# The update table's keys, sums and places made in eight groups during the first heads

**Profile.** One profiled execution on the slowest core, in us unless ns is written; L12 is line 12 of the kernel. 1 busy time (PEld: TensorE's weight loads), 2 busy tenths in 40 slices (PEclk: granted clock), 3 DMA queues, 4 the chain that ended last, 5 costly groups with the idle time before them and its releaser, 6 DMA issues.

```text
span 1140.7 us, 19534 instructions
## 1 busy us (share of the span) xinstructions
PE 1022.8 (90%) x6600; PEld 853.6 (75%) x6600; DVE 763.4 (67%) x1691; ACT 607.8 (53%) x1733; POOL 471.9 (41%) x411
## 2 busy tenths in 40 slices
PE   3877988989989988988889999998999999999997
PEld 2856877877877777777777787876778888787786
DVE  3685777867876786777778676767544544445787
ACT  2143887886776666667667678867111211113332
POOL 2052362352473374365455444324223233206664
PEclk9778999999998999899899999978999999999999
DMA  8101251332231112114112102627544454448998
GB/s 274 51 1 56 89 79 75 111 75 74 58 39 22 39 36 44 39 21 58 39 21 40 40 1 20 241 95 240 170 159 161 157 161 161 157 141 282 384 402 287
DMA packets 66429, 131.24 MB, mean 115 GB/s; under 512 B 13944, under 2 KB 23352, under 8 KB 65624
## 3 DMA queue, kind: packets, MB, share of 16 engines
q1 hardware_dynamic: 48752, 93.68, 25.6%
q0 software_dynamic: 17584, 36.33, 11.6%
HBM read 76.67 MB, written 53.31 MB: 114 GB/s over the span
## 4 chain that ended last, share of the span: by engine, by line
PE 47%; DVE 21%; ACT 16%; DMA 8%; issue 6%; POOL 1%; SPq 0%; DVEq 0%; POOLq 0%; ACTq 0%
PE O L832 6%; DMA out<-FO 5%; ACT PT L1106 5%; PE sg L1017 4%; PE work L707 4%; PE work L724 4%; PE sg L1016 4%; PE sg L1018 4%; ACT GT L1117 4%; DVE PT L1395 4%; PE cb L707 4%; DVE NM L1376 3%; PE work L725 3%; PE work L726 3%; ACT CTS L1125 2%
## 5 line engine op out<-in xcount | busy, mean ns | idle before, releaser
L1106 ACT ACTIVATE PT<-sg,NM 128x512 f32<-128x512 f32 (+3 forms) x256 | 135.6, 540 | 164.3 <-DVE NM L1376 163.2
L832 PE MATMUL O<-V,CTS 128*128 128x64 f32 x1280 | 173.2, 276 | 0.0
L832 PEld LDWEIGHTS O<-V,CTS 128*128 128x128 f32 x1280 | 166.0, 198 | 2.5
L1395 DVE SCALAR_TENSOR_TENSOR PT<-GT,RR,PT 128x512 f32<-128x512 f32 (+3 forms) x256 | 163.0, 657 | 2.3
L618 POOL TENSOR_SCALAR KG<-KRX,onehot 24x512 fp32r<-24x512 f32 x64 | 111.5, 1743 | 95.6 <-PE sg L810 95.1
L688 POOL DMA_INDIRECT XG<-xn_d,TLI x72 | 72.5, 1007 | 173.7 <-PE work L707 80.6
L1117 ACT ACTIVATE GT<-sg,NMG 128x512 f32<-128x512 f32 (+3 forms) x256 | 137.2, 550 | 6.5 <-PE sg L810 6.2
L1376 DVE TENSOR_REDUCE NM<-sg 128x1 f32<-128x512 f32 (+3 forms) x256 | 115.7, 472 | 28.7 <-PE sg L795 26.8
L601 POOL TENSOR_TENSOR rstd<-veps,mhalf 128x1 f32<-128x1 f32 x32 | 24.1, 752 | 226.8 <-DVE veps L1284 226.8
L707 PE MATMUL cb<-ident,PT 128*128 128x128 f32 x640 | 107.4, 284 | 8.6 <-DVE PT L1395 8.3
L793 PE MATMUL sg<-K,QT 128*128 128x512 f32 (+3 forms) x256 | 104.0, 406 | 9.9 <-ACT PT L1106 7.4
(11 more groups left out here) (247 smaller groups left out, 2559.6 us busy)
## 6 DMA issues: line engine op xcount, KB each, us to landing
y_d<-YG SPq DMA_DIRECT2D x72, 256.0 KB, 2.0
xn_d<-XN SPq DMA_DIRECT2D x32, 256.0 KB, 2.0
upd_d<-DP SPq DMA_DIRECT2D x16, 512.0 KB, 2.6
DP<-upd_d SPq DMA_DIRECT2D x4, 2048.0 KB, 10.6
FX<-in_L_attn_x SPq DMA_DIRECT2D x32, 256.0 KB, 8.2
out<-FO SPq DMA_DIRECT2D x32, 256.0 KB, 7.5
X<-in_L_attn_x SPq DMA_DIRECT2D x28, 256.0 KB, 3.0
ao_d<-DP SPq DMA_DIRECT2D x14, 512.0 KB, 8.7
```

What stands on the lines that cost most here:

```text
L832: last = pe.matmul(O[:, i, :], CTS[:, g % 2, o:o + P], V[:, n % 3, j, h // REP, :], start=j == 0, stop=j == i)
L1106: act.activation(PT[g % 2][:, OFF[i]:OFF[i] + w], SG[bank][:, at_:at_ + w], ACT.Exp, bias=NM[:, g % 2, i:i + 1], accum_out=LS[:, g % 2, 0, ...
L1395: dve.scalar_tensor_tensor(PT[g % 2][:, cols], GT[:, g % 2, cols], RR[:, g % 2, i:i + 1], PT[g % 2][:, cols], ALU.mult, ALU.add).then_inc( ...
```

**Starting point.**

| | us |
|---|---|
| median of 3 runs | 1138.54 |
| lowest, highest | 1133.18, 1146.86 |
| the profiled execution's own time | 1142.77 |
| its span in the trace | 1140.7 |
| TensorE busy in the span | 1022.8 |
| VectorE busy | 763.4 |
| ScalarE busy | 607.8 |
| GpSimd busy | 471.9 |

**Reference program.**

```python
xn = layernorm(x)
# attention: q, k, v from xn, rotated; per head two softmaxes, one of the causal
# scores, one of a rank-one "geo" product; out = (1 - s) * softmax(scores) @ v + s * softmax(geo) @ v
s = attention(xn, Wq, Wk, Wv, head_scales) @ Wo
# experts
logits = clip(xt @ gate_w.T, -50, 50)
top_w, top_idx = top_k(logits, 2);  rw = softmax(top_w)
deltas = softmax(expert_atom_weights) @ atoms                # 8 x 4096
weighted = deltas * sigmoid(importance)                      # 8 x 4096
rows, cols = mask_idx // 512, mask_idx % 512                 # 4096 places, some of them equal
vals = einsum('tk,tks->ts', rw, weighted[top_idx])
contrib = segment_sum((xt[:, cols] * vals).T, rows)          # an update of the 512 x 512 matrix
g = silu(xt @ W.T + contrib.T)
out = x + s * g
```

**Change tried.** The comparison of keys, the blocks of update values, the sums, the test for an earlier equal key and the places are made for 4 groups of 128 updates at a time, in steps 0 to 7 (VectorE's comparison) and 1 to 8 (TensorE's sums and VectorE's taking of them). The keys are read back from DRAM in eight parts of 512 into two buffers, not as one row of 4096. The sigmoid, the update values and the parts of the index are made in steps -3 and -2. The spreads go from steps 0 to 15 to steps 8 to 23, the scatters from steps 17 to 48 to steps 24 to 55. The steps before head 0 are three and not six; batch 1's x tiles are dealt to steps -2, -1, 0 and 1, and the shared matrix's transposes go from the beginning to step -2. Normalised tiles 2 and 3 have buffers of their own, and tiles 0 and 1 wait for no store. At the beginning, loads and projections are put in another order, and the transposes of `importance` and the products with `atoms` come after the four tiles' projections.

```diff
-FIRST = -6
+FIRST = -3
+UPS = 8
@@ tile_at
+        if g == r + NI - 1 + i:
+            return NI + i
         n = batch_at(g, r + 2 * i)
-        if n is not None:
+        if n is not None and n > 1:
@@ SyncE
-            sp.wait_ge(keys_out, 16)
-            sp.dma_start(idx_row, key_d.rearrange("(a s) -> a s", a=1).broadcast_to((P, NS))).then_inc(keys_in, 16)
+            def load_keys(u):
+                sp.dma_start(KEYR[u % 2], key_d[u * NI * P:(u + 1) * NI * P].rearrange("(a s) -> a s", a=1)
+                             .broadcast_to((P, NI * P))).then_inc(keys_in[u % 2], 16)
...
+            sp.wait_ge(keys_out, 16)
+            sp.wait_ge(pre["dve"], DVE_WEIGHTS)
+            load_keys(0)
+            load_keys(1)
...
+                if 0 <= g < UPS - 2:
+                    sp.wait_ge(equal_made, g + 1)
+                    load_keys(g + 2)
@@ TensorE
+            def update_sums(u):
+                name = ("up", u)
+                pe.wait_ge(block_made, 2 * (u + 1))
+                work_wait(pe, work_free, name)
+                dst = wbank(name)
+                for j in range(NI):
+                    for a in range(3):
+                        pe.matmul(dst[:, j * E * J4:(j + 1) * E * J4], EQ[:, j * P:(j + 1) * P], UPG[:, j, a, :],
+                                  start=a == 0, stop=a == 2)
+                for j in range(NI):
+                    last = pe.matmul(dst[:, NI * E * J4 + j:NI * E * J4 + j + 1], EQB[:, j * P:(j + 1) * P],
+                                     ones_row[:, 0:1], start=True, stop=True)
+                last.then_inc(wsem(name, work_full), 1)
...
+                if 1 <= g <= UPS:
+                    update_sums(g - 1)
...
+                if g == -2:
+                    weight_columns()
...
             transpose_x(0)
+            pe.wait_ge(pre["dve"], DVE_WXQ)
+            project_q(0)
             transpose_x(1)
             pe.wait_ge(pre["dve"], DVE_WEIGHTS)
+            project_rest(0)
+            project_q(1)
+            transpose_x(2)
+            project_rest(1)
+            project_q(2)
+            transpose_x(3)
+            project_rest(2)
+            project_q(3)
+            project_rest(3)
...
-            pe.wait_ge(pre["dve"], DVE_VALUES)
-            for n in range(NSC):
-                m, o = n // (NSC // 2), n % (NSC // 2) * E * J4
-                for a in range(3):
-                    last = pe.matmul(SG[m][:, o:o + E * J4], EQ[:, n * P:(n + 1) * P], UPX[:, n, a, :],
-                                     start=a == 0, stop=a == 2)
-            last.then_inc(pre["pe"], 1)
-            project_q(3)
-            project_rest(3)
-
-            pe.wait_ge(pre["dve"], DVE_EARLIER)
-            pe.wait_ge(fills, FILLS)
-            for n in range(NSC):
-                last = pe.matmul(SG[1][:, n:n + 1], EQB[:, n * P:(n + 1) * P], ones_row[:, 0:1], start=True, stop=True)
-            last.then_inc(pre["pe"], 1)
@@ VectorE
             def normalise(t):
                 dve.wait_ge(rstd_made, t + 1)
-                dve.wait_ge(xn_out[t % 2], 16 * (t // 2 + 1))
-                dve.tensor_scalar(XN[t % 2][:], x_tile(t), mv[t % 2][:, 0:1], rstd[t % 2][:, 0:1],
+                if t >= NI:
+                    dve.wait_ge(xn_out[t % 2], 16 * (t // 2 - 1))
+                dve.tensor_scalar(xn_tile(t), x_tile(t), mv[t % 2][:, 0:1], rstd[t % 2][:, 0:1],
                                   ALU.subtract, ALU.mult).then_inc(xn_made, 1)
...
+                if 1 <= g <= UPS:
+                    take_sums(g - 1)
...
+                if g == FIRST:
+                    update_values()
+                if g == FIRST + 1:
+                    update_parts()
+                if 0 <= g < UPS:
+                    equal_keys(g)
...
+            def equal_keys(u):
+                at_ = slice(u * NI, (u + 1) * NI)
+                eq = EQ.rearrange("p (n s) -> p n s", n=NI)
+                dve.wait_ge(keys_in[u % 2], 16 * (u // 2 + 1))
+                dve.tensor_tensor(eq, KEYR[u % 2].rearrange("p (n s) -> p n s", n=NI),
+                                  keyc[:, at_].unsqueeze(2).broadcast_to((P, NI, P)), op=ALU.is_equal).then_inc(equal_made, 1)
+                dve.tensor_tensor(UPG.rearrange("p n a (e j) -> p n (a e) j", j=J4),
+                                  UPR[:, at_, :, :].rearrange("p n a e -> p n (a e)").unsqueeze(3)
+                                  .broadcast_to((P, NI, 3 * E, J4)),
+                                  OH4[:, at_, :].unsqueeze(2).broadcast_to((P, NI, 3 * E, J4)), op=ALU.mult).then_inc(block_made, 1)
+                dve.wait_ge(equal_made, u + 1)
+                dve.tensor_tensor(EQB.rearrange("p (n s) -> p n s", n=NI), eq,
+                                  before[:].unsqueeze(1).broadcast_to((P, NI, P)), op=ALU.mult).then_inc(block_made, 1)
+
+            def take_sums(u):
+                name, at_ = ("up", u), slice(u * NI, (u + 1) * NI)
+                work_wait(dve, work_full, name)
+                dve.tensor_copy(UPDX[:, at_, :].rearrange("p n w -> p (n w)"), wbank(name)[:, 0:NI * E * J4])
+                dve.scalar_tensor_tensor(fcol[:, 3, at_], wbank(name)[:, NI * E * J4:NI * E * J4 + NI], 1.0, fcol[:, 2, at_],
+                                         ALU.min, ALU.mult).then_inc(wsem(name, work_free), 1)
+                work_emptied(dve, name)
+                dve.tensor_tensor(fcol[:, 1, at_], fcol[:, 0, at_], fcol[:, 3, at_], op=ALU.add).then_inc(sum_taken, 1)
+                dve.wait_ge(sum_taken, u + 1)
+                dve.tensor_copy(DSTI[:, at_], fcol[:, 1, at_]).then_inc(up_made, 1)
```

More of the change, by code:

```diff
@@ L79, in _step_uses @@
     if t is not None:
-        uses += [("xt", t), ("pa", t)]
+        uses += [("xt", t)]
+    if 1 <= g <= UPS:
+        uses += [("up", g - 1)]
+    if t is not None:
+        uses += [("pa", t)]
     t = tile_at(g, R_PB)
@@ L86, in _step_uses @@
         uses += [("mm", n)]
+    if g == -2:
+        uses += [("w", k) for k in range(NC)]
     return uses
@@ L91, in route_at @@
     return g // H if g >= 0 and g % H == 1 else None
-USES = [("xt", 0), ("xt", 1), ("pa", 0), ("pb", 0), ("xt", 2), ("pa", 1), ("pb", 1), ("xt", 3), ("pa", 2), ("pb", 2),
-        ("pa", 3), ("pb", 3)] + [("w", k) for k in range(NC)] \
+USES = [("xt", 0), ("pa", 0), ("xt", 1), ("pb", 0), ("pa", 1), ("xt", 2), ("pb", 1), ("pa", 2), ("xt", 3), ("pb", 2),
+        ("pa", 3), ("pb", 3)] \
     + [("tk", 0), ("tq", 0), ("kh", 0, 0), ("kl", 0, 0), ("mm", 0), ("kh", 0, 1), ("kl", 0, 1), ("qt", 0), ("qt", 1)]
@@ L160, in build @@
         DPv = DP[:].rearrange("p (c b e j) -> p c b e j", c=NC, e=E, j=J4)
[L161 to L165, removed]
+        at_sb = DP[0:A, NS:2 * NS]
+        imp_sb = DP[A:A + E, NS:2 * NS]
+        WF = DP[:, 2 * NS:2 * NS + NC * C].rearrange("p (k c) -> p k c", k=NC)
         SIG = DP[:, 3 * NS:3 * NS + NSC * E]
-        WQ = DP[:, NS + NS // 2:2 * NS].rearrange("p (k n) -> p k n", k=NC)
+        UPG = DP[:, 3 * NS + NSC * E:3 * NS + NSC * E + NI * 3 * E * J4 // 2].bitcast(BF16) \
+            .rearrange("p (n a w) -> p n a w", n=NI, a=3)
+        WQ = DP[:, 3 * NS + 512:3 * NS + 512 + NC * QC].rearrange("p (k n) -> p k n", k=NC)
+        KEYR = [DP[:, 4 * NS - 1024 + 512 * k:4 * NS - 512 + 512 * k].bitcast(I32) for k in range(2)]
         WKV = DP[:, 4 * NS - NC * 2 * KC:4 * NS].rearrange("p (k n) -> p k n", k=NC)
@@ L208, in build @@
         keyc = pb("keyc", [P, NSC], I32)
-        gw = pb("gw", [E, C])
+        gwq = pb("gwq", [P, C])
+        gw = gwq[0:E, :]
+        EQ = gwq[:, 0:C // 2].bitcast(BF16)
+        EQB = gwq[:, C // 2:C].bitcast(BF16)
         X = [pb(f"X{k}", [P, C]) for k in range(2)]
@@ L315, in x_arrived, with xn_tile @@
                 eng.wait_ge(x_in[t % 2], 16 if t < 2 else 16 * (t // 2 - 1))
-        WF = GT[:].rearrange("p a n -> p (a n)")[:, 0:NC * C].rearrange("p (k c) -> p k c", k=NC)
         zsrc = CTS[:].rearrange("p a n -> p (a n)")[:, 0:(E * CT + E) * 2]
-        UPX = CTS[:].rearrange("p a n -> p (a n)")[:, 1024:1024 + NSC * 3 * E * J4 // 2].bitcast(BF16) \
-            .rearrange("p (n a w) -> p n a w", n=NSC, a=3)
+        XNS = [GT[:].rearrange("p a n -> p (a n)")[:, k * C:(k + 1) * C] for k in range(2)]
+        def xn_tile(t):
+            return XNS[t - 2] if t in (2, 3) else XN[t % 2][:]
         TB = [work[0], work[1], CB[0], CB[1]]
@@ L386, in build @@
         keys_out = sem("keys_out")
-        keys_in = sem("keys_in")
+        keys_in = [sem(f"keys_in{k}") for k in range(2)]
+        wkv_in = sem("wkv_in")
+        xns_out = [sem(f"xns_out{k}") for k in range(2)]
+        equal_made = sem("equal_made")
+        block_made = sem("block_made")
+        sum_taken = sem("sum_taken")
+        up_made = sem("up_made")
+        hs_made = sem("hs_made")
         spread_made = sem("spread_made")
@@ L603, in scatter @@
             def scatter(c):
-                pool.wait_ge(scattered, 16 * c) if c > 0 else pool.wait_ge(spread_out, 16 * SPREADS)
```

(93 more changed lines are left out.)

135 lines of the change are left out of this document (50 added, 85 removed).

**Outcome.** The edit cost 0.7% of the run time.

The changed kernel takes 1150.05 us (median of 14 runs, 1140.54 to 1155.76) against 1143.53 us for the kernel before on the same chip (14 runs, 1131.59 to 1151.28). The ratio is 1.007, with a 95% interval of 1.004 to 1.010: it is a little slower, by about 8 us by that ratio and 6.5 us by the two medians. The forecast was 1129 us.

What follows compares the result with a forecast made beforehand. The prediction took a chain of waits to bound the first 86 us, with no engine full, and TensorE nearly full in heads 0 to 7. 1138.5 - 18.8 + 6.4 + 3 = 1129 us, range 1114 to 1143 us.

Steps and rivals of the forecast that it cites:

- The beginning: First 86 us: store wait, update table's blocks and masked equality leave the chain, 18.8 us off; first scores near 67 us.
- the cost of what moved: Heads 0 to 7 pay for the moved work: 6.4 us on TensorE and 3 us showing on VectorE.
- TensorE's sums: Heads 0 to 7: 8 groups of 16 small matmuls at 50 ns each, paid in full, 6.4 us.
- VectorE's group work: Heads 0 to 7: about 8 us with the comparison of keys, VectorE busy 31.86 of 40 us; 3 us shows.
- The dealing of the tiles: One x tile's projections move past head 0; claimed neutral in the sum.
- strongest way to slower: Sums' round trip through DMA, VectorE, TensorE and two PSUM banks: 3.5 us stalls in eight heads, 28 us, about 1148 us.

**Why the prediction was wrong.**

The forecast was 1129 us, and the kernel took 1150 us, 0.7% slower than before and not 1% faster. Its sum had one gain and two costs.

The beginning: the forecast took 18.8 us off the chain (a wait of 13.12 us for a tile's store, and VectorE's 3.4 and 2.3 us on the update table) and set the first scores near 67 us. The wait and the two operations did leave the chain (of the wait's 13.12 us, 7.4 us had been VectorE standing still ahead of the third tile). The first scores start at 62.4 us instead of 85.9, and head 0 at 83.9 instead of 111.6. But only part of that was gain: 174 matmuls had left the beginning, and TensorE's idle time there fell by 9.9 us (36.6 to 26.7). With the x tiles dealt as before and VectorE's work on seven of the eight update groups left out, head 0 began at 92.8 us, 18.8 us earlier than before, the very size of the term. That it fits so closely is in part luck: 136 matmuls had left the beginning in that kernel, and its granted clock there was 0.89 and not 0.83, and the forecast's sum had neither. At head 8 14.9 us of the gain were left (181.2 against 196.1 us).

The step that failed is the cost of what moved. The forecast charged heads 0 to 7 with 6.4 us for TensorE's sums and 3 us for VectorE, and called the later dealing of the x tiles neutral. Those heads became 35.8 us longer (84.5 to 120.3 us), which ate the 27.7 us and 8.1 us more; the rest of the kernel kept its length in the two traces.

- **VectorE's group work** was put at 8 us, with 3 us of it on the path. The three large operations take 0.68, 0.55 and 0.42 us a group and the four small ones about 0.8 us of program; one group filled VectorE for 2.2 us, so eight take about 17 us, an estimate, twice the 8. Leaving this work out for seven of eight groups brought head 8 14.1 us earlier with the tiles dealt as before, and 6.1 us with the changed dealing, in one trace each. That VectorE had been busy only 80% of the time there was no room for it: the work stands in VectorE's program directly ahead of the next row maximum, for which ScalarE's exponentials and then TensorE's scores wait. The Trainium skill, PSUM — Partial Sum Buffer, Engine vs sequencer instructions, calls the queues of ScalarE, VectorE and GpSimd strict FIFO. The trace agrees: the row maximum at 131.88 us starts only behind all the group work.
- **The dealing of the tiles** was called neutral. With the tiles alone put back to every second step, head 0 came 9.6 us later and heads 0 to 7 took 18.5 us less: net 8.9 us, and 16.9 us with the groups' VectorE work out of the way. The number of TensorE's matmuls up to head 8 stayed the same, as the forecast had it; their pace and the waits did not. Four rotations and normalisations came to VectorE in steps running, and TensorE waited 4.3 us for ScalarE to copy projections out of the two shared PSUM banks, where it had not waited for that before. Which of them makes the cost no run tells apart.
- **TensorE's clock** had no term at all. TensorE was granted 2.4 GHz throughout heads 0 to 7 before. After, it stood at 1.2 GHz for 30.7 us of them, which cost about 12.2 us, an estimate from its busy time in them; one fall came inside its wait of 4.8 us for an exponential. With the tiles dealt as before and the groups' VectorE work left out the granted clock was back at 0.99. With that work left out and the changed dealing kept it was 0.86, though TensorE waited no more than 1.9 us at once. So the waits for exponentials are not all that brings the half clock, and what does is not shown.
- **TensorE's sums**, the term of 6.4 us, cost nothing here: with 15 of 16 matmuls of seven groups left out those heads took 120.2 us and not 120.3. TensorE was idle 22.2 us there anyway. Where the heads were not crowded the term was about right: with the tiles dealt as before and the groups' VectorE work left out, but all sums kept, TensorE was busy 4.3 us more than in the kernel before, and heads 0 to 7 took 3.9 us more.

The forecast's strongest way to slower named stalls of 3.5 us in each head. The heads did stall, by 4.5 us each on average (35.8 over 8, moved work included), but hardly by the groups' round trip through DMA and PSUM that it described: with the tiles dealt as before and VectorE's part of the groups left out, and the key loads, the bank and the sums all kept, heads 0 to 7 took 88.4 us. The two shared banks had a smaller part in it, by the tiles and their 4.3 us of waits.

The main cause of the slower kernel is therefore what the change put into heads 0 to 7 besides TensorE's sums: VectorE's work on the update groups, and batch 1's four x tiles in steps running. With the groups' VectorE work left out for seven of eight groups and the tiles dealt as before head 8 began 23.0 us earlier (204.2 to 181.2) and the whole kernel took 0.987 of the kernel before (0.982 to 0.992). TensorE lost these 23.0 us in two ways: 12.1 us were the same matmuls at a slower pace (busy 155.4 us up to head 8 against 143.2), and 10.9 us were idle time (48.8 against 38.0).

How the 23.0 us divide between the groups and the tiles is open. They overlap, and the whole times weigh them otherwise than the traces. By the ratios to the kernel before, leaving out the groups' VectorE work gave 0.3% with either dealing (1.007 to 1.0038, 0.9899 to 0.9872), which is 3 to 4 us, with intervals that overlap, and dealing the tiles as before gave 1.7% both times, 19 us. By head 8 in the traces it was 6.1 or 14.1 us for the groups and 8.9 or 16.9 us for the tiles. Both ways the tiles cost something; that the groups' VectorE work does rests on the traces. And the traces of the pair with 14.1 us were not typical runs: the one with the groups was of an execution of 1144.7 us where the median is 1136.4, the one without them of 1117.1 us where the median is 1127.3. Nor is it settled how much of the groups' cost is their place in the step: made in the middle of the next step instead, nothing left out, heads 0 to 8 took 5.5 us less.

**What to carry to other kernels.**

Work that leaves a thinly used stage has to be priced in the stage that it enters, and there by what stands behind it in the same engine's program: an engine busy 80% of a stage may have no slack ahead of an instruction for which the others wait. Try such fillers where nothing urgent follows; here that gave 5.5 us in one trace. Price what is only dealt to other steps as well, even if the sum of the work stays. And where TensorE has the full clock in a stage, as in heads 0 to 7 of the kernel before, added waits can cost more than themselves, so the clock needs a term in the sum: here it made 12.1 of 23.0 us.

**What the runs showed that was not expected.**

From head 8 to head 63 all the kernels here run the same instructions, but for the last group's sums and the spreads and scatters, and yet the stretch has two lengths. The kernel before, the changed kernel and the one with the tiles alone put back take 574.7, 574.8 and 574.0 us at a mean clock of 0.96. So do, with 573.4 and 572.7 us, the one without the groups' three large VectorE operations and the one with the comparison later in the step. The two that leave all of the groups' VectorE work out take 563.3 and 564.5 us at 0.98. First the one with the tiles put back alone, then the one with the groups left out and the changed dealing:

```profile
195.30:769.30 574.00, 516.87 (x3852) 440.77 (x3851) 419.62 (x1105) 417.45 (x1313) 266.61 (x209) 0.96 0.24 63
```

```profile
198.10:762.60 564.50, 509.46 (x3863) 435.10 (x3862) 421.04 (x1101) 416.83 (x1313) 267.15 (x209) 0.98 0.23 64
```

The one without TensorE's sums is of the short kind too: its head 63 begins at 770.7 us, 564.0 us behind its head 8, against 574.8 us for the changed kernel. So in its profiled run the whole gain lies where next to nothing was taken away. In the two stretches shown, TensorE's idle time is nearly the same (57.1 and 55.0 us of the two above) and its busy time is not (516.9 and 509.5 us): the long kind has more half clock. This is larger than the effect of the change itself. Single runs of one kernel spread by as much: of the changed kernel's 14 runs, six lie between 1140.5 and 1144.0 us and eight between 1149.5 and 1155.8. What decides which length a run gets is open, and so is whether a kernel favours one of them. It is the reason why the verdicts here rest on when head 8 begins, and the ratios are taken only as far as their intervals go.
